# Key projection of the last gated stage from two scaled weights, and a later place for the last row's normalisation

### What is the reference?

```python
x = x + 0.5 * _L1_ffn_ref(_layernorm(x), W_r, W_k, W_v, mu_r, mu_k)
x = x + _L1_attn_ref(_layernorm(x), W_qkv, W_o)
x = x + 0.5 * _L1_ffn_ref(_layernorm(x), W_r, W_k, W_v, mu_r, mu_k)   # the stage that changes

def _L1_ffn_ref(x, W_r, W_k, W_v, mu_r, mu_k):
    x_prev = jnp.concatenate([jnp.zeros((B, 1, C), x.dtype), x[:, :-1, :]], axis=1)
    xr = mu_r * x + (1.0 - mu_r) * x_prev
    xk = mu_k * x + (1.0 - mu_k) * x_prev
    r = jax.nn.sigmoid(jnp.einsum('btc,dc->btd', xr, W_r))
    k = jnp.einsum('btc,dc->btd', xk, W_k)
    k_act = jnp.square(jax.nn.relu(k))
    return r * jnp.einsum('btc,dc->btd', k_act, W_v)
```

### Which lines change?

The normalisation of row 7 on ScalarE moves from behind the gates of row 2 to behind those of row 4. `OLD_K` and `MIX_K` go; the keys are two accumulating matmuls, `WK[:, 0]` with the row and `WK[:, 1]` with the shifted row, as the first gated stage does it (L1883, L1884). The key projection now waits for `Z2` itself, and `Z2` is overwritten only once the keys that read it are done.

```diff
-                            dve.wait_ge(old_ready, 2 * b + 1)
-                            some_wait(dve, k_done, b)
-                            nc.vector.scalar_tensor_tensor(out=MIX_K, in0=Z2[:, b % 2, 1:], scalar=MU_K, in1=OLD_K,
-                                                           op0=ALU.mult, op1=ALU.add).then_inc(mix_ready, 1)
-                            dve.wait_ge(old_ready, 2 * b + 2)
+                            dve.wait_ge(old_ready, b + 1)
...
-                            some_wait(act, mix_ready, 2 * (b - 1))
+                            some_wait(act, mix_ready, b - 1)
+                            some_wait(act, k_done, b - 1)
                             nc.scalar.activation(Z2[:, b % 2, 1:], tp2[:], ACT.Copy).then_inc(z2_ready, 1)
                             act.wait_ge(z2_ready, b + 1)
-                            some_wait(act, mix_ready, 2 * b)
-                            nc.scalar.activation(OLD_K, Z2[:, b % 2, 0:S], ACT.Copy, scale=VEC[:, 6:7]).then_inc(old_ready, 1)
+                            some_wait(act, mix_ready, b)
...
-                            if b == 2:
+                            if b == 4:
                                 normalise2(B - 1, range(TPB))
...
-                            pe.wait_ge(mix_ready, 2 * b + 1)
+                            pe.wait_ge(z2_ready, b + 1)
...
-                            nc.tensor.matmul(kp2[:, h, :], FW[:, 1, :], MIX_K, start=True, stop=True).then_inc(k_done, 1)
-                            pe.wait_ge(mix_ready, 2 * b + 2)
+                            nc.tensor.matmul(kp2[:, h, :], WK[:, 0, :], Z2[:, h, 1:], start=True, stop=False)
+                            nc.tensor.matmul(kp2[:, h, :], WK[:, 1, :], Z2[:, h, 0:S], start=False, stop=True).then_inc(k_done, 1)
+                            pe.wait_ge(mix_ready, b + 1)
```

More of the change, by code:

```diff
@@ L1188, in gated_attention_gated @@
                 TMP = tile("TMP", [P, S])
-                OLD_K, OLD_R, MIX_K, MIX_R = (GB[:, i * TPB:(i + 1) * TPB, :].rearrange("p t d -> p (t d)") for i in range(4))
+                OLD_R, MIX_R = (GB[:, i * TPB:(i + 1) * TPB, :].rearrange("p t d -> p (t d)") for i in range(2))
                 score = [ps(f"{n}score{i}", [P, 2, S], F32, c) for i in range(2)]
```

### What does the profiler show before the change?

The page is one execution under the profiler, slowest core; times in us unless marked ns, Lnnn a source line. Parts: engine busy times, 40 slices in busy tenths (PEclk is TensorE's granted clock), DMA queues, the critical chain, the costliest instruction groups (busy, mean ns, idle before and its releaser), DMA issues. The chain is left out here.

```text
span 1188.2 us, 20483 instructions
## 1 busy us (share of the span) xinstructions
PE 977.9 (82%) x6620; PEld 732.8 (62%) x6620; DVE 690.8 (58%) x1522; ACT 719.1 (61%) x1302; POOL 446.3 (38%) x950
## 2 busy tenths in 40 slices
PE   4469999992777752899999746889999999899986
PEld 4369999980333441899999624455555555555555
DVE  7954333332789858343333256767667666676636
ACT  2257777752668851677777363455656566575575
POOL 0057777772133210777777501121331403111111
PEclk9999999995889965899999958999999999999998
DMA  9312211123011000111212144435254342433202
GB/s 293 109 36 53 52 52 52 52 52 98 18 28 53 19 27 1 50 52 52 53 52 52 43 142 109 130 97 152 70 147 114 86 124 77 132 110 107 80 2 71
DMA packets 83095, 92.02 MB, mean 77 GB/s; under 512 B 20336, under 2 KB 53744, under 8 KB 82928
## 3 DMA queue, kind: packets, MB, share of 16 engines
q1 hardware_dynamic: 71928, 68.39, 20.0%
q0 software_dynamic: 9984, 20.47, 6.8%
q10 hardware_dynamic: 1080, 1.87, 0.5%
HBM read 61.05 MB, written 30.67 MB: 77 GB/s over the span
## 5 line engine op out<-in xcount | busy, mean ns | idle before, releaser
L1616 ACT ACTIVATE a_PT<-a_scoret 128x512 f32<-128x512 f32 x320 | 185.3, 602 | 157.2 <-PE a_scoret L1800 119.1
L596 DVE TENSOR_TENSOR m_H<-m_up,m_G 128x512 f32<-128x512 f32 x156 | 107.9, 692 | 204.9 <-PE m_up L702 139.6
L1398 DVE TENSOR_REDUCE a_RAW<-a_score 128x4 f32<-128x1024 f32 x128 | 155.0, 1215 | 97.2 <-PE a_score L1790 62.6
L577 POOL DMA_INDIRECT m_XB<-xs_scratch,m_TOKEN x156 | 151.7, 972 | 156.9 <-POOLq L340 110.0
L565 POOL DMA_INDIRECT ys_scratch<-m_Y,m_PLACE x156 | 154.4, 990 | 54.3 <-issue 44.9
L1787 PE MATMUL a_score<-a_KPAD,a_Q 128*128 128x512 f32 x320 | 147.1, 466 | 12.1 <-DMA a_KPAD<-qk_scratch 9.7
L1800 PE MATMUL a_scoret<-a_QPAD,a_K 128*128 128x512 f32 x320 | 150.7, 472 | 4.7 <-ACT a_PT L1616 2.7
L719 PE MATMUL m_yp<-W,m_H 128*128 x1248 | 152.2, 275 | 1.9 <-DVE m_H L596 1.9
L719 PEld LDWEIGHTS m_yp<-W,m_H 128*128 128x128 f32 x1248 | 146.3, 192 | 2.2 <-issue 2.2
L194 POOL TENSOR_TENSOR a_ln_m<-a_ln_ST 128x4 f32<-128x4 f32 x20 | 4.4, 221 | 355.9 <-DVE a_ln_ST L163 355.9
L661 ACT ACTIVATE m_WC<-WHI 128x1024 fp32r x78 | 82.7, 1061 | 33.3 <-PE m_up L702 32.5
(11 more groups left out here) (357 smaller groups left out, 2075.3 us busy)
## 6 DMA issues: line engine op xcount, KB each, us to landing
c_GB<-ys_scratch SPq DMA_DIRECT2D x32, 256.0 KB, 3.4
a_Q<-qk_scratch SPq DMA_DIRECT2D x32, 256.0 KB
a_K<-qk_scratch SPq DMA_DIRECT2D x31, 256.0 KB
qk_scratch<-a_HI SPq DMA_DIRECT2D x28, 256.0 KB, 3.4
a_KPAD<-qk_scratch SPq DMA_DIRECT2D x126, 48.0 KB
a_QPAD<-qk_scratch SPq DMA_DIRECT2D x124, 48.0 KB
WLO<-in_w_dram SPq DMA_DIRECT2D x2, 2048.0 KB, 12.9
qk_scratch<-a_LO SPq DMA_DIRECT2D x14, 256.0 KB, 3.7
```

The source lines that it names most:

```text
L577: nc.gpsimd.indirect_dma_start(XB[:, i % IN, t, :], None, XS, bass.IndirectOffsetOnAxis(ap=TOKEN[:, at:at + 1], axis=0)).then_inc(rows_in[ ...
L596: nc.vector.tensor_tensor(H[:, i % 2, half, :], up[half][:], G[:, half, :], ALU.mult).then_inc(h_ready, 1)
L1398: nc.vector.tensor_reduce(out.rearrange("p o j -> p (o j)"), read, axis=AX.XY, op=ALU.max).then_inc(max_done, 1)
L1616: nc.scalar.activation(PT[:, s % 2, u, :], scoret[u % 2][:], ACT.Exp, scale=SCALE).then_inc(exp_done, 1)
```

### What were the times without the change?

| | us |
|---|---|
| median of 3 runs (lowest, highest) | 1191.43 (1187.45, 1192.49) |
| profiled execution: its time, span | 1190.03, 1188.2 |
| busy over the span: PE, ACT, DVE, POOL | 977.9, 719.1, 690.8, 446.3 |
| 1155 to 1165: busy PE, DVE, ACT, POOL; granted clock | 6.66, 7.05, 3.23, 7.41; 0.99 |
| 1165 to 1172: busy PE, DVE, ACT, POOL; granted clock | 4.58, 3.96, 6.51, 0.00; 0.52 |
| 1172 to 1180: busy PE, DVE, ACT, POOL; granted clock | 8.00, 7.75, 6.39, 0.00; 1.00 |

### What did the forecast say?

TensorE was taken to set the pace of the second gated stage: from 1145.6, eight rows of 3.94 (31.5), leftovers 1.9, last values 1.0, last VectorE passes 2.5 reach 1182.5 against 1185.5. Forecast 1188.4 us, range 1185.0 to 1192.0.

### Did it help?

Run time stayed within half a per cent, down by 0.4%.

The medians of 20 runs each are 1185.09 us after and 1191.87 us before, a quotient of 0.9943. The ratio estimated from the runs is 0.996, with a 95% interval of 0.9947 to 0.9973; the single runs of one kernel spread by 8.3 and 9.5 us, so the gain of the whole kernel is known only to some 0.3 to 0.6%. The profiled execution after took 1183.95 us with a span of 1182.1 us.

The account below looks back on a forecast made before the run.

Parts of the forecast that it names:

- The wait: Second gated stage: ScalarE stands 5.21 us for GpSimd ahead of row 4's copy; the move takes it all away.
- TensorE's pace after: Second gated stage: TensorE sets the pace; a second key matmul adds 0.86 us per row, so 3.94 us per row.
- What the two halves are worth: Second gated stage: removed wait and clock loss, 9 to 10 us, mostly given back by 8 times 0.86, leaving 3 us.
- The half clock: Second gated stage: granted clock of 0.52 in the stretch behind ScalarE's wait, going away with that wait; no separate size.
- The way to end slower: Second gated stage: a fuller TensorE gets half the clock for three rows, 3.94 us more each, about 1200 us.

### Why was the prediction right in its time and wrong in its terms?

The main cause of the gain is the later place of row 7's normalisation. With only that moved, the second gated stage, from its first transpose to its last addition, took 34.83 us against 39.94 us, 5.11 us less, and the kernel 1180.9 us against 1186.79 us. The key half, a second key matmul in place of a pass on ScalarE and one on VectorE, works against it: with only the keys changed the stage took 43.12 us, and with both changes 36.71 us, 1.88 more than with the move alone.

**The wait, held.** The prediction said that ScalarE stands still because row 7's normalisation comes ahead of row 4's copy in its order and has to wait for GpSimd, and that behind the gates of row 4 it would find GpSimd done. The wait was 5.21 us before; after, ScalarE arrives at 1164.12 and GpSimd ended at 1162.50. With the keys alone changed the wait stayed, at 4.85 us. With the move alone 0.71 us of it was left, so there the later place removes most of the wait and not all.

**TensorE's pace after, held.** The prediction added 0.86 us for a second key matmul to a row of 3.08 us, expected 3.94 us with TensorE full, and added up TensorE's work to a stage of 36.9 us. It measured 3.94 and 36.71. The sum came out because after the change TensorE is nearly always busy (34.06 of 36.71 us), so adding up its work is adding up the stage. An fp32 matmul of 512 columns takes 0.86 us here in two instructions.
**What the two halves are worth, failed.** The prediction said that the removed wait and the clock loss, about 9 to 10 us, are mostly given back by 8 times 0.86 us, which leaves 3. Both terms were far too large, and the errors cancelled: on its own the move gained 5.11 us, and the keys on top of it cost 1.88 us, not 6.9. The two terms share one wrong step, that without the wait TensorE would set the pace at 3.08 us per row while VectorE has slack; the same error stands in both and cancels in their difference. Three things stood behind that.

- The pace without the wait isn't TensorE's 3.08 us. The prediction read the rows late in the stage as full on TensorE; there TensorE was catching up after the wait. With the wait gone and the keys as before, rows came every 3.25 us, with VectorE busy 9.90 of 10.00 us. So VectorE had no slack there, and a row that it paces pays 3.94 - 3.25 = 0.69 us for the second matmul, not 0.86. With eight rows of 3.08 us the prediction's sum would give about 30 us for the stage without the wait; it measured 34.83.
- Not every row pays it. With the old keys TensorE was idle for `MIX_K` ahead of the keys of rows 0 and 2 (1.01 us for row 2 in the trace before, in the line below), and the new keys do not wait for it. From row 3's transposes to row 4's took 3.94 us with both changes and 4.52 us with the move alone: there the key half gains 0.58 us. From row 2's to row 3's it costs the whole 0.86 us, in the three intervals behind row 4 0.64 to 0.69 us each, and over all intervals 1.88 us.

```profile
1156.35 1.12 PE L1856 MATMUL a_score<-c_GB,FW 128*128 128x512 f32 x2 [1.01 <-DVE c_GB L1440]
```

- The half clock was cheap before. The granted clock was 0.52 from 1165 to 1172, and the row behind the wait took 5.75 us; in the kernel before with five idle matmuls put into the wait, the granted clock behind it was 1.00 and that row took 4.36 us, but the stage still took 39.31 us, only 0.63 us less. The Trainium skill's page TensorE: Matmul & The Clock Gate, section What's actually happening, says that a gate sets the array's clock to 1.2 or 2.4 GHz by how busy the engine has lately been; the two runs agree, 0.52 (near the lower of the two) behind 4.38 us without work and 1.00 behind the same stretch filled with matmuls.

**The two halves do not add.** The move gains 5.11 us with the old keys and 43.12 - 36.71 = 6.41 us with the new ones. With the new keys TensorE sets the pace, so it pays in full for both effects of the wait: with only the keys changed, the time from one row's transposes to the next is 7.35 us instead of 3.94 where it waits, and behind that, at a granted clock of 0.56, 6.94 instead of 3.94; 3.41 and 3.00 us are the 6.41. With the old keys VectorE's pace hides most of the clock's part: 0.63 of the 5.11 us went with the half clock alone.

**The way to end slower, not met.** It was that a fuller TensorE gets only half the clock for three rows, for about 1200 us. With both changes the granted clock is 1.00 over the stage, with TensorE busy for 34.06 of 36.71 us. In this stage the lower clock came behind a stretch without work: 0.52 behind 4.38 us before, 0.56 behind 3.25 us with only the keys changed.

**The time.** 1188.4 us was predicted and 1185.09 us measured, only 0.09 us above the low edge of the range of 1185.0 to 1192.0; that it fell inside was partly luck. The medians differ by 6.78 us. The stage accounts for 3.23 us of that, a ratio of 0.9973; a second comparison of the same two kernels gave 0.9974 (0.9958 to 0.999). The profiled stage of the same kernel began at 1142.71 once and at 1139.89 the other time, so a difference of a few microseconds in the whole kernel is not all the change's. How much of the first comparison's remainder is scatter stays open.

### What carries over to other kernels?

An instruction that waits for a long chain on another engine can hold up unrelated work behind it, so look whether its reader allows a later place in its engine's order; here two rows later was worth 5.11 us, and nothing was removed. Before moving work from one engine to another, find out which engine will set the pace once the known wait is gone: rows seen just behind a stall show an engine that is catching up, not the pace of the stage. When two changes act on the same stall, price them singly and together, as their effects need not add.

### What was not expected of the hardware?

With only row 7's normalisation moved, GpSimd's chain for that row (24 small operations) took from 1152.34 to 1163.30, 10.96 us; with both changes it took 8.95 us, from 1153.55 to 1162.50. Single operations on the same 128x4 elements take about 0.20 us or 0.56 to 0.74. Timelines of GpSimd and of VectorE with the move alone, first GpSimd:

```profile
1158.81 0.58 POOL L207 TENSOR_TENSOR a_ln_v<-a_ln_v 128x4 f32<-128x4 f32 x1
1159.47 0.59 POOL L208 TENSOR_TENSOR a_ln_v<-a_ln_v 128x4 f32<-128x4 f32 x1
...
1160.72 0.20 POOL L207 TENSOR_TENSOR a_ln_v<-a_ln_v 128x4 f32<-128x4 f32 x1
1161.00 0.20 POOL L208 TENSOR_TENSOR a_ln_v<-a_ln_v 128x4 f32<-128x4 f32 x1
```

```profile
1158.59 0.74 DVE L1440 SCALAR_TENSOR_TENSOR c_GB<-a_Z,VEC,c_GB 128x512 f32<-128x512 f32 x1
1159.25 0.74 DVE L1444 SCALAR_TENSOR_TENSOR c_GB<-a_Z,VEC,c_GB 128x512 f32<-128x512 f32 x1
...
1160.52 0.68 DVE L1457 SCALAR_TENSOR_TENSOR a_TMP<-a_R,a_scoret 128x512 f32<-128x512 f32 x1
```

The two slow ones end 0.06 to 0.07 us behind a VectorE pass whose two tiles both lie in SBUF (1159.33 and 1159.99); the two fast ones run beside a pass that reads one tile from PSUM. The Trainium skill's page SBUF — State Buffer, section SBUF: two separate sides, says that GpSimd and VectorE share a pair of ports, held for a whole instruction, and that a VectorE operation with two SBUF inputs takes it too; these lines agree. So does the trace with only the keys changed: VectorE did nothing from 1156.74 to 1162.61 there, the ten operations of the chain that start in that stretch took 0.20 to 0.22 us each, and the whole chain took 7.94 us. No run changed the VectorE passes for this purpose. The slow operations lengthen just the chain that the normalisation waits for: with the move alone it took 2.01 us longer than with both changes, and ScalarE still waited 0.71 us for it. That the wait would be gone with a faster chain follows from these numbers, but was not run.
